# A graph kernel: one group in four of the turned one-hots is made on ScalarE by a square and a positive part

**Trace summary.** One profiled execution on the slowest core, in us unless ns is written; L12 is line 12 of the kernel. 1 busy time (PEld: TensorE's weight loads), 2 busy tenths in 40 slices (PEclk: granted clock), 3 DMA queues, 4 the chain that ended last, 5 costly groups with the idle time before them and its releaser, 6 DMA issues. The chain is left out here.

```text
span 2395.7 us, 52225 instructions
## 1 busy us (share of the span) xinstructions
PE 1763.4 (74%) x18592; PEld 1296.1 (54%) x18592; DVE 1620.8 (68%) x5021; ACT 865.5 (36%) x1784; POOL 926.5 (39%) x853
## 2 busy tenths in 40 slices
PE   3777789768857807666599985738999666399996
PEld 1333444333323307555488864627888555288875
DVE  7999711431152258288888865888889488788974
ACT  6444300111121100100577741007787200378761
POOL 2000000000010000277477746746777277177760
PEclk9999999888978955555799995559999755699997
DMA  1323400000000032288244426944444188244430
GB/s 71 115 111 113 143 1 0 1 1 0 0 0 1 1 125 75 65 271 254 82 119 120 123 56 166 301 141 116 120 125 116 56 262 258 92 119 126 120 88 27
DMA packets 130722, 244.36 MB, mean 102 GB/s; under 512 B 35519, under 2 KB 47982, under 8 KB 129390
## 3 DMA queue, kind: packets, MB, share of 16 engines
q1 hardware_dynamic: 86046, 176.81, 23.2%
q0 software_dynamic: 25440, 45.06, 7.6%
q10 hardware_dynamic: 19056, 20.23, 2.9%
HBM read 203.55 MB, written 38.46 MB: 101 GB/s over the span
## 5 line engine op out<-in xcount | busy, mean ns | idle before, releaser
L1348 POOL DMA_INDIRECT sum_ring<-h_tab,gather_row x504 | 563.2, 1118 | 255.9 <-issue 151.7
L1738 PE MATMUL psum<-sum_table,nodes 128*81 128x240 f32 x1800 | 419.8, 367 | 0.0
L1776 PE MATMUL psum<-sum_key_hot,sum_lo_coef 128*128 128x200 bf16 x3456 | 384.5, 260 | 28.5 <-DVE sum_key_hot L1494 14.3
L1776 PEld LDWEIGHTS psum<-sum_key_hot,sum_lo_coef 128*128 128x128 f16 x3456 | 330.5, 114 | 75.5 <-DVE sum_key_hot L1494 21.8
L1694 PE MATMUL psum<-as_parts,sum_table 128*128 128x25 bf16 x7344 | 231.4, 183 | 156.0 <-DVE sum_table L1393 156.0
L1484 DVE TENSOR_TENSOR sum_lo_coef<-sum_lo_hot,coef 128x512 f16<-128x512 f16 x864 | 324.0, 415 | 0.1
L1494 DVE TENSOR_SCALAR sum_key_hot<-iota_key,scan_b 128x200 bf16<-128x200 bf16 x1296 | 303.7, 296 | 18.3 <-PE psum L1776 16.4
L1694 PEld LDWEIGHTS psum<-as_parts,sum_table 128*128 128x128 bf16 x7344 | 211.7, 104 | 176.0 <-issue 176.0
L1668 ACT ACTIVATE sum_table<-psum 128x500 f32<-128x500 f32 x432 | 251.3, 582 | 143.5 <-PE psum L1776 129.9
L1738 PEld LDWEIGHTS psum<-sum_table,nodes 128*81 128x81 f32 x1800 | 251.1, 151 | 59.1
L1348 POOL DMA_INDIRECT xT<-h_tab,gather_row x216 | 242.4, 1122 | 65.9 <-issue 65.6
(11 more groups left out here) (330 smaller groups left out, 2019.1 us busy)
## 6 DMA issues: line engine op xcount, KB each, us to landing
sum_table<-e_lo SPq DMA_DIRECT2D x204, 384.0 KB
sum_lo_hot<-d_lo SPq DMA_DIRECT2D x216, 256.0 KB
d_lo<-adj_lo_hot SPq DMA_DIRECT2D x102, 256.0 KB
sum_ring<-h_tab,gather_row POOLq DMA_INDIRECT x504
attr<-in_attr ACTq DMA_DIRECT2D x6, 1088.0 KB
h_tab<-sum_table ACTq DMA_DIRECT2D x3, 1525.0 KB
xT<-h_tab,gather_row POOLq DMA_INDIRECT x216
d_xT<-xT SPq DMA_DIRECT2D x1, 1600.0 KB, 6.1
```

The source lines that it names most:

```text
L1348: nc.gpsimd.indirect_dma_start(out=ring(p % SLOTS)[:, k, :], out_offset=None, in_=h_tab, in_offset=bass.IndirectOffsetOnAxis(ap=at, axis=0 ...
L1738: last = nc.tensor.matmul(psum[0:WIDE + 1, OUT_BANK + b % 2, 0:BATCH * REG], lhsT=nodes[:, h, 0:WIDE + 1], rhs=table[:, b % 2, h].rearrang ...
L1776: last = nc.tensor.matmul(to[:, :, at:at + WIN], lhsT=lo_coef[:, c % COEF_RING, part, :, k], rhs=key_hot[:, c % SUM_KEY_RING, k].rearrange ...
```

**Old kernel.**

| what | value |
| --- | --- |
| time, median of three runs | 2416.57 us |
| time of the profiled execution | 2397.39 us |
| span in the profile | 2395.7 us |
| VectorE busy | 1620.8 us (68%) |
| TensorE matmuls busy | 1763.4 us (74%) |
| ScalarE busy | 865.5 us (36%) |
| GpSimd busy | 926.5 us (39%) |
| one-hots, line 1393 (204 instructions) | 137.3 us, 673 ns each |
| small matmuls, line 1694 (7344) | 231.4 us busy, 156.0 us idle before them |

**Computes.**

```python
h = h_in @ W
alpha_src = h @ a_src
alpha_dst = h @ a_dst
alpha = alpha_src[src] + alpha_dst[dst] + alpha_e
alpha = leaky_relu(alpha, 0.2)
m = segment_max(alpha, dst)
ea = exp(alpha - m[dst])
coef = ea / segment_sum(ea, dst)[dst]
out = segment_sum(h[src] * coef[:, None], dst) + b
```

**Modification.** In each turn of the loop the fourth group's one-hots come from ScalarE. It forms the square of (partition number minus low bits) and then the positive part of one minus that square, which is 1 where the two are equal and 0 elsewhere. Both results lie in buffers of their own. The fourth slot of `lo_rep` is loaded again once the positive part is made (`act_used`). VectorE makes the one-hots of the other three groups as before, and every pick.

```diff
+            act_hot = flat_bf[:, 22400:22400 + HALF * P]
+            act_off = flat_bf[:, 6 * HALF * P:7 * HALF * P]
...
-                        sp.wait_ge(lo_used, i * 4 + (k + 1))
+                        if k < 3:
+                            sp.wait_ge(lo_used, i * 3 + (k + 1))
+                        else:
+                            sp.wait_ge(act_used, i + 1)
                         sp.dma_start(lo_rep[:, k, :], e_lo[...].partition_broadcast(P)).then_inc(pick_landed[k], 16)
...
-                dve.sem_inc(lo_used, 4)
+                dve.sem_inc(lo_used, 3)
...
                 with dve.Fori(0, TIMES - 1) as i:
                     for k in range(4):
-                        dve.wait_ge(pick_landed[(k + 1) % 4], i * 16 + (32 if k == 3 else 16))
-                        one_hot(k + 1)
+                        if k != 2:
+                            dve.wait_ge(pick_landed[(k + 1) % 4], i * 16 + (32 if k == 3 else 16))
+                            one_hot(k + 1)
                         pick(i, k)
...
+                act.sem_inc(act_used, 1)
+                with act.Fori(0, TIMES) as i:
+                    act.wait_ge(pick_landed[3], i * 16 + 16)
+                    act.wait_ge(act_used, i + 1)
+                    nc.scalar.activation(act_off, lo_rep[:, 3, :], ACT.Square, bias=part_id[:], scale=-1.0
+                                         ).then_inc(act_squared, 1)
+                    act.wait_ge(act_squared, i + 1)
+                    act.wait_ge(summed, i * 4 + 1)
+                    nc.scalar.activation(act_hot, act_off, ACT.Relu, bias=one_col[:], scale=-1.0
+                                         ).then_inc(act_used, 1)
...
                 with pe.Fori(0, TIMES) as i:
                     for k in range(4):
-                        pe.wait_ge(lo_used, i * 4 + (k + 5))
+                        if k < 3:
+                            pe.wait_ge(lo_used, i * 3 + (k + 4))
+                        else:
+                            pe.wait_ge(act_used, i + 2)
+                        places = lo_T[:, k % 2, :] if k < 3 else act_hot
                         pe.wait_ge(rows_used, i * 4 + (k + 1))
```

More of the change, by code:

```diff
@@ L1234, in gnn_kernel @@
         pick_landed = [sem(f"gat{l}_pick_landed{k}") for k in range(4)]
-        lo_used, table_rows, rows_used, summed = (
-            sem(f"gat{l}_{k}") for k in ("lo_used", "table_rows", "rows_used", "summed"))
+        lo_used, act_squared, act_used, table_rows, rows_used, summed = (
+            sem(f"gat{l}_{k}") for k in ("lo_used", "act_squared", "act_used", "table_rows", "rows_used", "summed"))
         as_turned, as_moved, as_stored, as_landed = (
@@ L1387, in _ @@
                                         ).then_inc(parts_ready, 1)
-                dve.sem_inc(lo_used, 4)
+                dve.sem_inc(lo_used, 3)
                 dve.sem_inc(summed, 1)
                 def one_hot(k):
-                    nc.vector.tensor_scalar(lo_T[:, k % 2, :], lo_rep[:, k % 4, :], part_id[:], None,
+                    nc.vector.tensor_scalar(lo_T[:, k % 4 % 2, :], lo_rep[:, k % 4, :], part_id[:], None,
                                             ALU.is_equal).then_inc(lo_used, 1)
@@ L1416, in _ @@
                     for k in range(4):
-                        dve.wait_ge(pick_landed[(k + 1) % 4], i * 16 + (32 if k == 3 else 16))
-                        one_hot(k + 1)
+                        if k != 2:
+                            dve.wait_ge(pick_landed[(k + 1) % 4], i * 16 + (32 if k == 3 else 16))
+                            one_hot(k + 1)
                         pick(i, k)
                 for k in range(4):
-                    if k < 3:
+                    if k < 2:
                         dve.wait_ge(pick_landed[k + 1], 16 * TIMES)
@@ L1694, in _ @@
                                 last = nc.tensor.matmul(psum[:, PICK_BANK + k % 2, c * NT:(c + 1) * NT],
-                                                        lhsT=lo_T[:, k % 2, c * P:(c + 1) * P],
+                                                        lhsT=places[:, c * P:(c + 1) * P],
                                                         rhs=as_parts[:, part, :],
```

**After the run.** Change in run time: +3.2%.

The changed kernel takes 2496.14 us (median of four runs, 2493.74 to 2497.59) where the kernel before takes 2418.73 us in the same comparison: the ratio is 1.0319, with a 95% interval from 1.0298 to 1.0340. It is 77 us slower.

The account below looks back on a forecast made before the run. The prediction took the fourth slot's loop of landing, ScalarE's two passes and hand-overs to bound the turn. It took 6.7 us a turn against 6.4, 0.3 x 51 = 15 us more, so 2432 us, range 2406 to 2462.

Parts of the forecast that it names:

- the circle that the slot runs in: Fourth slot in the fetch: load, landing, square, positive part, reload; a turn can't be under 6.3 us, 6.7 us taken.
- A comparison of 0.62 us a turn leaves VectorE, and little of it can arrive.: VectorE in the fetch: 32 us at face value over 51 turns, but a turn shortens by only 0.1 to 0.2 us.
- smallest turn of 6.0 us: Turn of the fetch: the third group's pick will wait for TensorE too, so a turn takes 6.0 us at the least.
- The two passes take 2.9 us.: ScalarE's square and positive part: 1.45 us for 1536 elements, 2.9 us for both, estimated from a 2025-element cast of 1.91 us.
- A load of 384 KB lands after 3.1 + 0.5 us.: Fourth slot's load: 3.1 us from issue as for 408 KB beside gathers only, some 0.5 us more for another load in flight.
- the turn before was taken as 6.4 us: Fetch of the kernel before: 449 to 468 matmuls in 20 us, 36 for a group, make 6.4 us for four groups.
- The loads behind wait too, since they are issued in order.: Loads queued behind the fourth slot's load in the fetch wait with it; no size of its own was given.

**Why the prediction was wrong.**

The prediction had the direction right and named the circle that the slot runs in, and it made the size far too small: 2432 us with a range up to 2462, where 2496 us were measured, 15 us of loss forecast against 77 us measured.

**The main cause.** The fourth slot of the source buffer is loaded again only when ScalarE has run two passes over it, so issue, landing, square and positive part stand in one circle, one round of it for each turn of the loop, and all other loads are issued in order behind that slot's. In the trace of the changed kernel one round is 4.5 us of landing, two passes of 1.57 us and 0.3 us of hand-overs, 8.0 us (means between 1060 and 1120 us of the span); a turn takes 8.1 us there, where it took 6.3. Three kernels show that this is the main cause. In one VectorE makes all one-hots as before and ScalarE's results are used by nobody, but the slot is held for its passes: it takes 2480 us where the kernel before takes 2409, 71 us more, with turns of 8.0 us; ScalarE's reads and writes and a held first load are in it too. With the same passes as in the change, but the slot released after the first of them, 54 us are lost and the turns are 7.1 us. With the passes cut to 16 columns (0.31 us each) and the slot released after the first, the turn is 6.3 us again, though the kernel still takes 24 us more than before; in its trace all of the excess of the fetches lies in the first 20 groups of each.

**"A comparison of 0.62 us a turn leaves VectorE, and little of it can arrive."** The outcome held. With passes of 0.31 us a turn was as long as before, 1368 matmuls in 60 us in both, and the third pick of a turn waited 0.43 us for TensorE, since its one-hots are made only one group ahead. That wait is seen, but that it alone holds the turn is not shown, as the DMA engines are 0.92 busy in both kernels. The prediction's smallest turn of 6.0 us was not reached. From the 21st group on the three fetches took 224.3 us in that kernel and 225.0 before, so next to nothing of VectorE's saving arrived.

**"The two passes take 2.9 us."** They take 2 x 1.575 = 3.15 us. This is 0.25 us a turn, 13 us over 51 turns, if all of it shows. The prediction scaled a cast of 2025 elements. The Trainium skill ("ScalarE: Activation LUTs", section "Rules for kernel authors") has a rule for it: about 0.3 us for an ACTIVATE with a per-partition bias plus about 0.83 ns for an element. By that it is an estimate of 1.57 us for 1536 elements, and the trace agrees: 1575 ns for 1536 and 307 ns for 16. The same section advises VectorE rather than ScalarE for a positive part; here a comparison took VectorE 0.61 us, and the pair on ScalarE 3.15 us.

**"A load of 384 KB lands after 3.1 + 0.5 us."** This is the step that failed: the term for landing was too small. The 3.1 us came from a single load of 408 KB with only gathers beside it, and in the fetch up to four loads are on their way. The 0.5 us for another load was worked out from no row; at the 292 GB/s at which the fetch moved data, 384 KB take 1.3 us, an estimate. From issue to the square that it starts, the fourth slot's load took 4.6 us in the mean from the seventh to the fifteenth turn of the three fetches, 10.2 to 11.0 us in the first turn of each, and 5.05 us over all 51 turns. So landing was 1.0 us longer than assumed in the later turns and 1.45 us in the mean of all, 1.45 x 51 = 74 us. With 4.6 + 3.15 + 0.3 = 8.05 us the round is as long as the 8.0 us from square to square, where the prediction's own terms add up to 6.8 us and it took 6.7. Over whole fetches the mean round is 5.05 + 3.15 + 0.3 = 8.5 us; the kernel before took 7.0 us a turn there (118.4 to 121.3 us for 17), and the difference of 1.5 us gives 75 us for 51 turns, close to the 77 measured. Two smaller slips stand beside it: the turn before was taken as 6.4 us where 60 us of the trace give 6.3, and one number stood for every turn, where in the profiled executions the first five turns of a fetch lost 2.5 us each and the later ones 1.6.

The trace of the kernel before had a sign of it. This load was issued at 1066.52 us and waited for until 1072.53 us, 6.0 us:

```profile
1066.52 0.33 SPq L1302 DMA_DIRECT2D sum_table<-e_lo  x1
...
1072.53 0.83 DVE L1393 TENSOR_SCALAR sum_table<-sum_table,part_id 128x1536 bf16<-128x1536 bf16 x1 [0.64 <-DMA sum_table<-e_lo]
```

It is a slow one (its neighbours, issued at 1063.27 and 1064.77, were used 5.5 us later without a wait), and 6.0 us in the sum would have forecast too long a turn, since a load lands sooner when the turns are longer.

**"The loads behind wait too, since they are issued in order."** It holds, and it is why a hold of one slot in four costs all. In the kernel where the slot is held for ScalarE's passes and VectorE does all comparisons, VectorE waits 12.2 us for loads in 60 us, against 1.0 us before.

**What the prediction did not see.** The first load of the slot was held as well, until ScalarE had issued the store of a 1525 KB table. The start of a fetch looked 10 us later for it, 30 us in all. Alone the held load costs 1 to 10 us (ratio 1.0024, 1.0004 to 1.0043), and freeing it in the changed kernel leaves the ratio at 1.0310 (1.0285 to 1.0336), so next to nothing: the head start is mostly gone a few turns later, when the loads behind it land as late as before.

**What stays open.** When the slot is released already by the square and the first load is freed too, 48 us of loss remain (ratio 1.0180, 1.0149 to 1.0211). Three things are left in that kernel and were not told apart: the square in the slot's circle, both passes between landing and TensorE, and ScalarE's own reads and writes beside the loads. The circle is closed there too: 5.3 us of landing, 0.17 us and the square's 1.57 us make 7.1 us, which is the turn; but since the landing time moves with the turn, this does not rule the others out. Open as well are some 18 of the 24 us that the kernel with the short passes loses, as the held first load alone costs 6.5 us (the medians), and whether the picks' waits or the loads hold the turn at 6.3 us. A fifth slot, or a second one for ScalarE alone, was not tried.

**What to carry to other kernels.**

Before giving a step of a pipeline to an idle engine, write down the circle of each buffer it touches: issue, landing, every pass until the release. An engine's idle time says nothing of it; 3.15 us on an engine with nothing to do replaced 0.61 us on a busy one, and between 1060 and 1120 us the turn grew by 1.8 us.

Take the landing time from the stretch itself, from an issue of the queue to the wait that it ends, with as many loads in flight as there will be; 3.6 us, from a load of like size elsewhere, was short by 1.0 us in the later turns and by 1.45 us in the mean. And where an engine makes one step only one group ahead of another, taking such a step away can turn into a wait: here 4.0 of the 5.0 us that VectorE was spared came back as waits for TensorE.

**What the runs showed of the hardware.**

Landing time is not a constant of the load. From the seventh to the fifteenth turn of the three fetches the same load of 384 KB landed after 4.6 us in the mean in the changed kernel (turns of 8.0 us, DMA engines 0.83 busy between 1060 and 1120 us), after 5.4 us with the slot released by the square (7.2 us, 0.87 busy) and after 5.9 us with the slot released by a square over 16 columns only (6.4 us, 0.92 busy). So a longer hold of a slot is partly paid by shorter landings: in the changed kernel the slot's release came 2.6 us later relative to its landing than before, and between 1060 and 1120 us the turn grew by 1.8 us. The reverse took back part of the early release.

The Trainium skill ("DMA: Bandwidth & Descriptors", section "Issuing engines are not separate DMA queues") says that transfers run on the same 16 engines and interleave whichever engine starts them. The trace agrees as far as it goes: the first fetch's loads, issued by SyncE, landed late beside ScalarE's store of 1525 KB and GpSimd's scatters. In the changed kernel the load issued at 1012.47 us, right behind the store, landed 10.2 us later, where one issued at 1064.18 us took 4.17 us; in the kernel before VectorE waited 4.2 us at one of the early loads.
